# Moving start-up work of a fused decoder's cross-attention: first value fold, first context statistics and a context load

**Profile.** How to read it: one execution, slowest core, us unless ns; L and a number is a source line. 1 busy time by engine, 2 the same in 40 slices (tenths; PEclk the granted TensorE clock), 3 DMA queues, 4 the chain that set the end, 5 groups by cost and what they waited for, 6 DMA issues and landing times. The chain is left out here.

```text
span 1279.8 us, 32620 instructions
## 1 busy us (share of the span) xinstructions
PE 1149.7 (90%) x12726; PEld 898.5 (70%) x12726; DVE 1134.4 (89%) x2851; ACT 876.7 (69%) x1227; POOL 643.5 (50%) x545
## 2 busy tenths in 40 slices
PE   6689999999999999999999999999997649888878
PEld 4557777677777777777777777777776528878778
DVE  7879999899999989999998989998986679999984
ACT  4869888888988888898888888888882422222211
POOL 5547675757767575767757576776332200000000
PEclk9789999999999999999999999999998766667666
DMA  4159999999999999999999999898996100000000
GB/s 162 25 128 215 183 203 195 193 201 197 210 187 192 192 196 204 202 199 191 197 189 191 196 211 201 164 206 156 198 194 149 42 0 2 5 6 6 5 5 6
DMA packets 665505, 185.73 MB, mean 145 GB/s; under 512 B 653922, under 2 KB 662278, under 8 KB 665222
## 3 DMA queue, kind: packets, MB, share of 16 engines
q1 hardware_dynamic: 665350, 183.64, 74.1%
HBM read 19.44 MB, written 0.82 MB: 16 GB/s over the span
## 5 line engine op out<-in xcount | busy, mean ns | idle before, releaser
L1222 PE MATMUL ps<-pT,xa_hi 128*128 128x128 f16 x2288 | 381.0, 217 | 17.3 <-ACT uT L1044 17.2
L1021 ACT ACTIVATE e<-ps,bias 128x1444 f32<-128x1444 f32 (+1 forms) x208 | 305.6, 1469 | 121.2 <-DVE bias L1098 120.3
L1226 PE MATMUL ps<-pT,xa_hi 128*128 128x128 f16 x2288 | 380.8, 217 | 3.3 <-DMA pT<-p 3.2
L1223 PE MATMUL ps<-pT,xa_lo 128*128 128x128 f16 x2288 | 381.0, 217 | 0.0
L1096 DVE TENSOR_REDUCE nmax<-ps 128x1 f32<-128x1444 f32 (+1 forms) x208 | 343.8, 1653 | 11.1 <-PE ps L1206 10.1
L1108 DVE TENSOR_TENSOR p<-e,p 128x1408 f16<-128x1408 f32 (+3 forms) x288 | 304.3, 1097 | 37.5 <-ACT p L1029 36.7
L1029 ACT ACTIVATE p<-e 128x1408 f16<-128x1408 f32 (+1 forms) x208 | 287.8, 1384 | 13.7 <-ACT e L1021 0.4
L971 POOL TENSOR_TENSOR p<-e,p 128x1408 f16<-128x1408 f32 (+1 forms) x128 | 196.7, 1558 | 167.4 <-ACT p L1029 167.4
L1222 PEld LDWEIGHTS ps<-pT,xa_hi 128*128 128x128 f16 x2288 | 222.1, 98 | 44.8 <-issue 31.7
L1204 PE MATMUL ps<-xT_hi,q_hi 128*128 128x512 f16 (+1 forms) x624 | 230.0, 369 | 6.3 <-PEq L40 3.8
L1223 PEld LDWEIGHTS ps<-pT,xa_lo 128*128 128x128 f16 x2288 | 222.1, 98 | 12.9
(11 more groups left out here) (248 smaller groups left out, 1919.0 us busy)
## 6 DMA issues: line engine op xcount, KB each, us to landing
raw<-in_ctx SPq DMA_DIRECT2D x16, 704.0 KB
pT<-p SPq DMA_TRANSPOSE x416, 3.7
f_wq<-in_L_ffn_w_q SPq DMA_DIRECT2D x1, 1024.0 KB, 5.2
f_wqt<-in_ffn_wq_t SPq DMA_DIRECT2D x2, 512.0 KB, 7.6
raw<-in_ctx SPq DMA_DIRECT2D x48, 18.0 KB
x_tok<-in_x SPq DMA_DIRECT2D x4, 200.0 KB
out_x<-ost SPq DMA_DIRECT2D x6, 128.0 KB, 1.9
wk_d<-in_wk_d SPq DMA_DIRECT2D x1, 512.0 KB, 5.3
```

Source lines behind the costliest of these rows:

```text
L1021: act.activation(e32[t % E_BUF][rows, :], score_banks(t)[rows, 0:T], ACT.Exp, bias=bias[rows, t % N_BUF:t % N_BUF + 1]).then_inc(e_done, 1)
L1222: pe.matmul(out, hi, ph, start=n == 0, stop=False)
L1223: pe.matmul(out, lo, ph, start=False, stop=False)
L1226: pe.matmul(out, hi, pl, start=False, stop=False)
```

**Starting point.**

- median of 3 runs: 1281.55 us (1279.46 to 1281.69)
- profiled execution: 1281.55 us, span in the trace 1279.8 us
- TensorE busy (matmul): 1149.7 us, 90%
- VectorE busy: 1134.4 us, 89%
- ScalarE busy: 876.7 us, 69%
- GpSimd busy: 643.5 us, 50%
- DMA, transposes and loads: 74.1% of 16 engines' span

**Task.**

```python
def _L0_xattn_ref(x, latents, shift, scale, ln1_w, ln1_b, ln2_w, ln2_b, Wq, Wkv, Wout):
    # x: the context (16, 1444, 128); latents: the tokens (16, 100, 128); 16 heads of 64
    xn = layernorm(x, ln1_w, ln1_b)
    ln = layernorm(latents, ln2_w, ln2_b)
    q = ln @ Wq
    kv = xn @ Wkv
    k, v = jnp.split(kv, 2, axis=-1)
    ...
    q = q * (1.0 + scale[:, None, :, None]) + shift[:, None, :, None]
    qk = jnp.einsum('bihd,bjhd->bhij', q, k) * DIM_HEAD ** (-0.5)
    attn = jax.nn.softmax(qk, axis=-1)
    out = jnp.einsum('bhij,bjhd->bihd', attn, v)
    return out.reshape(b, -1, INNER) @ Wout
x = _layernorm(x + _L0_attn_ref(x, ...))
x = _layernorm(x + _L0_xattn_ref(ctx_1024, x, ...))
x = _layernorm(x + _L0_ffn_ref(x, ...))
```

**Change tried.**

- The six steps of the value fold (`values_folded` on TensorE, `values_folded_out` on ScalarE) stand in slots 1 to 6 instead of 0 to 5. On ScalarE each step now stands behind the tile's exponent and high half instead of ahead of its exponent.
- The four query jobs of the first batch, which use the same PSUM bank as the folds, stand in slots 7, 9, 10 and 11 instead of 6, 7, 9 and 10.
- SyncE loads context 3 in slot 0 of batch 0 instead of slot 4. Ahead of that load it waits for `xh_done` 2, the end of the norm of context 1.
- VectorE aggregates the statistics of context 1 (part 3) ahead of the first maximum instead of behind it.

```diff
-Q_SLOTS, FIRST_Q_SLOTS = (1, 6, 9, 10), (6, 7, 9, 10)
-V_SLOT = 0
+Q_SLOTS, FIRST_Q_SLOTS = (1, 6, 9, 10), (7, 9, 10, 11)
+V_SLOT = 1
...
                 turn_high(t)
                 turn_low(t)
-                if i == (0 if b else 4) and b + 3 < B:
+                if i == 0 and b + 3 < B:
                     sp.wait_ge(xh_done, b + 2)
                     context_load(sp, cx, a, Batch(None, b + 3))
...
                 if 0 <= v < ALL_TILES and group_end(v):
                     take_values(v)
-                if V_SLOT <= t < V_SLOT + 6:
-                    values_folded_out(t - V_SLOT)
                 if t < ALL_TILES:
                     exponent(t)
...
                 if t < ALL_TILES:
                     high_half(t)
+                if V_SLOT <= t < V_SLOT + 6:
+                    values_folded_out(t - V_SLOT)
                 for _, of, g in asked:
                     queries_hi(of, g)
...
-            for part in range(3):
+            for part in range(4):
                 context_stats(dve, cx, Batch(None, 1), part)
             for t in range(ALL_TILES + DRAIN):
                 b, i = divmod(t, NM)
                 if t < ALL_TILES:
                     maximum(t)
-                if t == 0:
-                    context_stats(dve, cx, Batch(None, 1), 3)
```

**Effect.** Run time went up by 0.77%.

The changed kernel takes 1290.86 us (median of 4 runs, 1289.13 to 1291.18) beside 1281.18 us for the kernel before: 9.7 us more, ratio 1.0077 with a 95% interval of 1.0061 to 1.0093. The span in the trace grew from 1279.8 to 1289.7 us.

What follows compares the result with a forecast made beforehand. The prediction took TensorE to limit the cross-attention stage. Its terms, 0.4 + 3.4 + 1.0 = +4.8 us, were cut to +4 for slack in the first batch: 1285.6 us, range 1280.5 to 1290.0.

Steps and rivals of the forecast that it cites:

- the load's price: Cross-attention start: SyncE's wait for context 1's norm delays tile 1 to about 96 us; 3.4 us stall, 1.0 us slow clock.
- the earlier maxima: First cross-attention tiles, VectorE: the second maximum can come about 1 us sooner, the third about 0.8 us sooner.
- The rival: Cross-attention start: tile 1 nearly in time, earlier maxima remove the 2.47 us wait and slow clock; 1278.8 us; faster 0.10.
- the term of +0.4 us for the fold and the earlier maxima: First cross-attention tiles, TensorE: maxima come sooner, but one 1.16 us fold falls behind the 2.47 us wait; about +0.4 us.

Runs made afterwards that it cites:

- run 2: Not a follow-up run: in "tiles 2 to 12 run 2 to 3 us ahead of the kernel before", "run" is a verb.

**Why the prediction was wrong: one stall of three was seen.**

The forecast was 1285.6 us (+4), range 1280.5 to 1290.0; measured were 1290.86 us (+9.7). The measured time lies above the range. The direction was right, and the forecast was less than half of the change.

**The main cause.** The +9.7 us come from new waits of TensorE, the engine that sets the pace, in the first tiles of the cross-attention and at its first batch border. They have three origins, and behind each wait of about 3 us or more comes a stretch at the lower clock. (1) SyncE's wait for the norm of context 1 ahead of the load holds back the transposes of tile 1: alone it made the kernel 4.4 us slower (1.0034). (2) The last query job in slot 11 instead of 10 makes the second batch wait for `q_lo`: alone 3.5 us (1.0029). (3) The fold step behind the high half on ScalarE makes the next fold on TensorE wait: with the load's wait away, undoing it took the ratio from 1.0062 to 1.0020, some 5 us; with the load's wait present it gave back only 2.9 us in the trace, and the medians (1288.26 against 1290.86 us) are not clear of each other's noise. The difference is in part the uncommonly early start of one trace (last section), and whether the two waits also cover each other is not shown. Taken in one order, the traces give the whole: the last tiles of the cross-attention trail those of the kernel before by 3.0 us with slots and aggregation changed alone, by 8.3 us with the fold order as well, and by 12.5 us with the load too.

**Right in mechanism, near in size by some luck: the load's price.** I had worked out a stall of 3.4 us plus 1.0 us of slow clock, tile 1 turned at about 96 us. With the load alone moved the stall was 2.9 us, the second half of tile 1 arrived at 95.75 us, and the tiles behind came 4.05 us late. Two terms were off in opposite directions: the stall was 0.5 us shorter, and the next 4 us ran at a mean clock of 0.57 instead of 0.75, which is 1.7 us lost and not 1.0. Their sum, 4.6 us, is near the 4.7 us that tile 6 came late, and 0.7 us of this was regained by tile 16. In the changed kernel itself the delay did not reach TensorE where I had it, at the values of tile 1: it held the high half of tile 4 on ScalarE for 3.73 us, and TensorE then waited 3.18 us for the fold copy behind it.

**Right: the earlier maxima.** I said 1 us for the second and 0.8 us for the third; they came 1.02 and 0.74 us earlier, and the gain went nowhere, as TensorE was held by other waits.

**The rival.** The way to a faster kernel, tile 1 nearly in time and no wait for the third exponent, did not come about: the transposes of tile 1 went out 9.5 us later (89.80 us instead of 80.26), and a fold wait of 2.95 us took the place of the 2.47 us. Its 1278.8 us is also 2.75 us below the kernel before, where the wait and the slow clock that it names sum to 3.5.

**Wrong: the term of +0.4 us for the fold and the earlier maxima.** I counted only the 1.16 us of TensorE's work that moved behind a wait, and not who empties its bank. The fold on TensorE may start only when ScalarE has copied out the step before. That copy used to stand ahead of the exponent and was done early; behind the high half it ends at 78.71 us for the first step, when TensorE had been idle for 2.95 us. It also hangs on everything the high half waits for, such as the 3.73 us for tile 1. The first copy in the kernel before and in the changed one:

```profile
71.97 0.60 ACT L1068 ACTIVATE gv<-ps 128x512 f32<-128x512 f32 x1 [7.34 <-PE ps L1239]
...
78.13 0.58 ACT L1068 ACTIVATE gv<-ps 128x512 f32<-128x512 f32 x1
```

The 2.95 us replace the old wait of 2.47 us and are not the loss by themselves: the fifth maximum is still 0.74 us early. The loss comes right behind: the next fold waits another 1.27 us for its copy, so that the scores of tile 4 start at 85.73 us instead of 83.33, and the one after it waits 1.39 us. Between tiles 4 and 6 the order is worth 3.1 us with the load's wait present (the trace falls back by 8.2 us, by 5.1 us with the order undone) and 4.1 us without it (3.3 us lost, 0.8 us gained); by the last tiles it is 2.9 and 5.2 us.

**Wrong: the query slots were left out.** The prediction has no term for the move of the last query job from slot 10 to 11, though the diff shows it. Slot 11 leaves one tile, 4.3 us, before TensorE needs all four jobs, and in it stand ScalarE's four activations (1.4 us), the high half (1.4 + 0.3 us), `q_hi` (0.6 us) and, on GpSimd, `q_lo` (0.94 us) behind a part of the norm (4.4 us). All of these durations stood in the trace of the kernel before. The measured wait was 3.60 us; with this move alone the later tiles came 3.65 us late. In the five traces with that job in slot 11, changed kernel included, the tiles fell back by 4.2 to 5.7 us between tiles 12 and 16, and by 0.2 us in the two variants with it in slot 10.

**Not foreseen: some is given back.** The last tile is 12.5 us late but the span only 9.9 us longer. The expert layer that follows is a chain through few matmuls. The first 16 matmuls of its key fold, in the chain of the changed kernel:

```profile
1012.57 2.39 PE ps L1789 x16
```

and in that of the kernel before:

```profile
1000.30 3.23 PE ps L1791 x16
```

By the first one-hot comparison the changed kernel is 10.5 us late (1052.05 us against 1041.57). The mean granted clock was 1.00 from 1010 to 1014 us of the changed kernel and 0.60 from 1000 to 1004 us of the kernel before. Up to the same comparison the lateness shrank by 0.1 us with the load alone moved and by 1.8 us with the query job alone, and by 0.1 to 2.8 us over the traces of all seven changed kernels. Which level of the clock a short burst meets thus differs between traces. As the sign is always the same, the one trace of the kernel before may stand on the long side: its execution, 1281.55 us, was 0.9 us above the median of 21 later ones (1280.68 us). How much of the 2.6 us would be found in the mean of many executions was not tested.

The Trainium skill, "TensorE: Matmul & The Clock Gate", Part 1, says that half rate is the default state and that activity releases it. The traces agree: with the query job alone moved, a wait of 3.01 us ended at 127.69 us, and the mean clock was 0.66 from 128 to 132 us and 1.00 from 132 to 136 us.

**What to carry to other kernels.**

Price a moved piece of side work on every engine that handles it, and above all the piece that frees its buffer: an engine that sets the pace waits for the last link of that handshake. In an in-order queue a step inherits all the waits of what stands ahead of it, so one late DMA can surface as a wait for another engine. A new wait can stand where an old one stood, so the loss is read from when the later tiles start and not from the sum of the waits. Look at every constant in the diff: the last slot before a batch border has a deadline, which can be checked by adding the durations behind it.

**What the runs showed of the hardware.**

VectorE's norm of four blocks took 3.65 us instead of 1.11 us when GpSimd began its subtraction 0.37 us after it. Timeline of the changed kernel:

```profile
74.86 3.65 DVE L715 TENSOR_SCALAR xh<-raw,cmv,crs 128x127 f32<-128x127 f32 x4
75.23 3.15 POOL L971 TENSOR_TENSOR p<-e,p 128x1408 f16<-128x1408 f32 x2 [2.61 <-ACT p L1029]
```

And of the changed kernel with the fold order and the load put back, where the norm was through, at 75.99 us, before GpSimd began:

```profile
74.88 1.11 DVE L715 TENSOR_SCALAR xh<-raw,cmv,crs 128x127 f32<-128x127 f32 x4
...
76.14 3.07 POOL L971 TENSOR_TENSOR p<-e,p 128x1408 f16<-128x1408 f32 x2 [2.39 <-ACT p L1029]
```

In the second trace the third maximum starts at 76.75 instead of 79.21 us, and the wait of TensorE for the third exponent (2.5 us before the change) is down to 0.2 us, so that tiles 2 to 12 run 2 to 3 us ahead of the kernel before. In that trace the score matmuls reached the higher clock some 3 us after the first of them, in the changed kernel some 5. In the other six traces, the kernel before included, GpSimd's work overlapped the norm as in the first one, and the norm took 3.3 to 3.8 us and ended 0.4 to 0.6 us after that work. So the early start may be one trace's luck, and the 3.0 us by which the later tiles trail may flatter what was left of the change; against this stands that the traced execution, 1283.19 us, was not a short one, as the median of its ten is 1282.58 us. The Trainium skill, "SBUF — State Buffer", section "Who interferes with whom", says that VectorE in a mode with two ports and GpSimd lock a shared pair of ports for a whole instruction, and names `tensor_scalar` among the operations that can enter such a mode. The two traces agree with it: in the first the norm ended 0.1 us after GpSimd's work did, in the second nothing overlapped it and it took 1.11 us.
